# Cross-attention and FFN layers on one core: queries, gate biases, weight loads and slot reloads rearranged

## The chip, the core and the metric

The kernel runs on 1 core of one Trainium2 chip, as one launch. The time is that of the device in microseconds (us), the median of several runs. The engines are TensorE (PE), VectorE (DVE), ScalarE (ACT), GpSimd (POOL) and SyncE (SP), which here issues nearly all DMAs. They work side by side and are tied together by semaphores that the kernel sets and waits for by hand.

## The reference, cut to what matters

x is [16, 56, 512], the context ctx is [16, 1500, 512], all float32. Four stages, each added to x, each on the layer norm of x:

```
x = x + topk_gate(ln(x), ctx)     # per batch b and column d: the 34 largest of 56 channels of ctx[b, :56, d] ... choose paths
x = x + moe_ffn(ln(x))            # 16 experts, 2 of them per token, plus a shared expert
x = x + attend(ln(x), ctx)        # Q = t Wq + bq; K = ctx Wk + bk; softmax(Q K^T / sqrt(512)) ctx
x = x + lora_ffn(ln(x))           # base matrix, softmax gate less a threshold, 8 low-rank experts
```

In the third stage scores are (t Wq + bq)(ctx Wk + bk)^T. The kernel folds Wq Wk^T into one matrix (`mq`), so that a query is one product, q = t mq + bq Wk^T, and the term of bk is one number per token, `qbk` = t (Wq bk) + bq bk, which the maximum of the softmax needs. In the second stage each token adds gate-weighted biases: gates [17] times `eb3` [17, 512].

## The kernel before, in words

Tokens lie in T = 8 tiles of 128 rows; a tile holds two batches (2 x 56 rows used). `xnat` holds x, `normed` its layer norm, `xnT` the transpose. Context lies in four slots of 125 x 12 x 512 (3.07 MB each).

**Search (0 to 318 us).** For each of 16 batches the context is loaded into one of two slots (`next_ctx`, SP: it waits until PE has transposed batch b-2), turned by PE (`turn_ctx`), evicted by ACT (`evac`), and searched by DVE, PE and ACT in six half steps (`search` on each engine: DVE compares, PE sums, ACT copies the sums with `partial_copy`, PE counts, DVE halves the ladder). SP issues other loads between the context loads by the table `beside`: constants after batch 3, Wq, Wk, W_base, A_w after batches 8 to 11, B_w (`lora_b`, runs of 64 bytes) after 12, small ones after 13 and 14.

**Gates, first FFN's routing (318 to 427).** PE turns each normed tile (`ln_turn`) and between tiles multiplies it by the router matrix (`router`, lines 920 to 929): stationary is the 128 x 128 token tile, moving the 16 router columns. DVE takes the logits after the last one, and works out slots. Then `at_pos` (128 x 2048) and `at_block` are built, and PE multiplies them 16 times (line 962 on).

**Experts (427 to 514).** 22 blocks of 128 rows, bound by PE; not touched.

**Combine and queries (514 to 580).** POOL gathers the 16 expert rows (`gathered`). PE turns the gates, and `shared_out(t)` writes the shared expert's output and the gate bias of tile t to one of three banks (`OUT_BANK`, lines 943 to 951). DVE adds it (line 1652), adds the two gathered rows (line 1656), takes statistics (line 1659), and for each pair of tiles normalises (`pair_norm`) and multiplies by Wq bk from PSUM (`q_part`, line 1646), accumulating into `qbk`. PE turns the pair and makes its queries (`pair_turn`, `pair_q`), ACT evicts them with the bias (line 643). After the last, ACT spreads the first tile's queries over four row groups (`spread`, 16 copies, line 661, into `qr`, which shares its place with `mq`). SP loads the first four slots once all gathers have landed.

**Attention (580 to 850).** Eight tiles, two batches each, in two pairs of slots. For a tile: DVE turns 32 x 32 blocks (`block_turn`, 8 steps m), PE makes scores in row tiles (`score`), DVE and ACT the softmax, PE transposes the probabilities and makes the output in 48 matmuls (line 721), slot reloads are issued when the output is half done (`o_half`) and done (`o_done`). The last FFN of the tile before runs between (`tile_...`). Each tile's turned blocks for m 0 to 3 are made while the tile before is in its output, in DVE's program order ahead of that tile's addition.

The order of all this is written out by hand in each engine's program; each engine works in order.

Of the kernel before, what the change touches and what calls it, by code (L numbers as in the profile page):

```python
# [9 lines left out]
ALU = mybir.AluOpType  # L10
# [27 lines left out]
def bass_xattn_ffn_layers(nc, A, out):  # L38
# [32 lines left out]
    with ctx:  # L71
# [3 lines left out]
        def sem(name):  # L75
# [53 lines left out]
        qr = mq[:, :, :].rearrange("p k (c n) -> p k c n", c=QD)  # L129
# [8 lines left out]
        uv_rows = hsh[0:1, 1024:1024 + 2 * D].rearrange("p (m n) -> p m n", m=2)  # L138
        partial = [mq[:, :, :].rearrange("p k n -> p (k n)")[:, SPAD + P * n:SPAD + P * (n + 1)].bitcast(BF16) for n in range(2)]
# [3 lines left out]
        cand = sb("cand", [P, KD, C])  # L143
# [14 lines left out]
        lower = sb("lower", [P, GR * GR + T * E])  # L158
        reset = sb("reset", [P, KD * C])
        eb3 = sb("eb3", [E + 1, D])  # L160
        route = sb("route", [P, 2 * P + T * E + STEPS64 + NH + 2 + 2 * T])
# [10 lines left out]
        tabs = sb("tabs", [P, 5 * T * E])  # L172
# [25 lines left out]
        sel = [sb(f"sel{n}", [P, KD, C]) for n in range(2)]  # L198
        f1 = sb("f1", [P, KD, C])
        f2 = sb("f2", [P, KD, C])  # L200
# [21 lines left out]
        gateT = work[0:E + 1, 0:TOK]  # L222
# [5 lines left out]
            sel_ready flag_ready fb_tp_done fb_evac dve_fb dve_red pool_cr pool_over full_ready fsum_done  # L228
            fb_done wait_over act_over zeroed bias_loaded x_loaded const_loaded w_loaded tp_done tp_evac
# [5 lines left out]
            pool_bias experts_done o_half q_done q_evac qr_ready qbk_done qbk_ready block_turned  # L235
            s_done neg_bias exp_done pt_done pt_evac o_done o_added gl_done gl_copied exp9 w_ready hw_ready
            hwT_done hwT_evac fin_done fin_added stored last_var last_root last_ready last_turned last_xT_evac pre_dve pre_cc logits_exp stats_done dve_qb""".split()
# [14 lines left out]
        def _(sp):  # L252
# [43 lines left out]
            def small_weights():  # L296
                weights(rw[:, :, :], A["L0_ffn_router_w"].rearrange("(k p) n -> p k n", p=P))
                weights(eb3[0:E, :], A["L0_ffn_eb3"])
                weights(eb3[E:E + 1, :], row(A["L0_ffn_sb3"]))
# [18 lines left out]
            def next_ctx(b, p):  # L318
# [4 lines left out]
            beside = {3: constants,  # L323
                      8: lambda: weights(wq, A["L1_xattn_Wq"].rearrange("(k p) n -> p k n", p=P)),
                      9: lambda: weights(wk, A["L1_xattn_Wk"].rearrange("(k p) n -> p k n", p=P)),
                      10: lambda: weights(wb, A["L1_ffn_W_base"].rearrange("(k p) n -> p k n", p=P)),
                      11: lambda: weights(aw, A["L1_ffn_A_w"].rearrange("e r d -> (e r) d")),
                      12: lora_b, 13: small_weights, 14: row_weights}
# [41 lines left out]
            def cslot_load(b, n, h):  # L370
                ctx_part(b, slot[n], slice(h * SJ // 2, (h + 1) * SJ // 2), cslot_loaded[n])
# [3 lines left out]
            for n in range(4):  # L375
                if n == 2:
                    sp.wait_ge(s["combined"], T)
                for h in range(2):
                    cslot_load(n, n, h)
            with sp.Fori(0, T // 2 - 1) as i:  # L380
                for p in range(2):
                    for h in range(2):

                        sp.wait_ge(s[("o_half", "o_done")[h]], 2 * i + p + 1 + 2 * h)
                        for a in range(2):
                            cslot_load(4 * i + 2 * p + a + 4, 2 * p + a, h)
# [8 lines left out]
        def _(pool):  # L395
# [12 lines left out]
            def split(b, p):  # L408
                pool.wait_ge(s["sel_ready"], b + 1)
                pool.sem_inc(s["pool_over"], 1)  # L410
# [3 lines left out]
                pool.sem_inc(s["pool_over"], 1)  # L414
# [32 lines left out]
        def _(act):  # L447
# [128 lines left out]
            for h in range(2):  # L576
# [3 lines left out]
                ln_evac(1, range(4 * h, 4 * h + 4))  # L580

# [1268 lines left out]
```

## Time and profile before

| | us |
|---|---|
| runs | 849.04, 853.64, 855.26 (median 853.64) |
| the profiled execution | 851.47 |
| its span, first to last instruction | 849.7 |
| PE / DVE / ACT / POOL busy | 726.1 / 594.9 / 463.1 / 89.8 |
| DMA | 141.43 MB, mean 166 GB/s |

A row of the timeline gives start, duration, engine, line, operation, output<-inputs, shape and count, and in brackets the idle time before it and what ended it. A row of the windows gives busy time of PE, weight loads, DVE, ACT and POOL with counts, then the granted TensorE clock (1.00 is 2.4 GHz, 0.50 is 1.2 GHz), the DMA share and GB/s. A row of the chain gives start, duration and what the chain of work that ended last stood in. "issue" is time in which an engine waited for nothing that the profile shows.

### The profile page before, as it was taken

The numbers are of one execution on the slowest core, as the hardware profiler recorded it, in microseconds if no ns is written. First come the engines' busy times: TensorE is split into PE (matmuls) and PEld (weight loads), VectorE is DVE, ScalarE is ACT, GpSimd is POOL, SyncE is SP. The second block draws the span as 40 slices with busy tenths as digits, with TensorE's granted clock in tenths as the row PEclk, the third lists the DMA queues.
The fourth block names the chain that finished last, engine by engine and source line by source line (L and its number), as shares of the span: only waits on it lengthen the run. The fifth ranks groups of instructions, "written<-read, shape, count | busy, mean of one in ns | idle before, by whom it ended". The sixth has DMA issues, their size and how long they took to land.

```text
span 849.7 us, 19610 instructions
## 1 busy us (share of the span) xinstructions
PE 726.1 (85%) x7127; PEld 487.1 (57%) x7127; DVE 594.9 (70%) x1451; ACT 463.1 (55%) x851; POOL 89.8 (11%) x87
## 2 busy tenths in 40 slices
PE   3748889888889976789989999977799989999995
PEld 3647888777778864386544443664354445445442
DVE  3669999877988988765445555756468568669652
ACT  3748888777878862522055551225635636744721
POOL 2011112111121110000122204200000000000000
PEclk9979999999999997867999999999899999999998
DMA  8996767999897307990123425799298787788400
GB/s 201 213 227 154 180 170 194 226 202 211 175 199 184 74 2 217 310 335 6 50 81 134 148 100 161 210 221 227 69 230 197 176 214 190 181 208 219 139 12 12
DMA packets 51503, 141.43 MB, mean 166 GB/s; under 512 B 10410, under 2 KB 28506, under 8 KB 44941
## 3 DMA queue, kind: packets, MB, share of 16 engines
q1 hardware_dynamic: 47974, 130.72, 62.9%
q0 software_dynamic: 3040, 9.96, 4.1%
q8 instruction: 34, 0.56, 0.3%
q14 instruction: 23, 0.18, 0.1%
q10 hardware_dynamic: 432, 0.01, 0.0%
HBM read 130.97 MB, written 9.70 MB: 166 GB/s over the span
## 4 chain that ended last, share of the span: by engine, by line
PE 31%; DVE 22%; DMA 20%; issue 10%; ACT 10%; SPq 4%; POOL 2%; DVEq 0%; ACTq 0%; POOLq 0%
DMA slots<-in_ctx_dram 20%; PE bank L721 10%; PE banks L721 10%; ACT hsh L477 4%; PE bank L751 4%; DVE work L1671 4%; PE banks L743 2%; ACT slots L464 2%; SPq L257 2%; DVE st L1328 2%; DVE wbT L1232 2%; SPq L289 2%; POOL slots L431 2%; PE bank L975 2%; DVE hsh L1671 2%
## 5 line engine op out<-in xcount | busy, mean ns | idle before, releaser
L464 ACT ACTIVATE slots<-banks 128x500 f32<-128x500 f32 x192 | 112.8, 595 | 57.0 <-PE banks L743 50.3
L743 PE MATMUL banks<-ident,slots 125*128 125x125 f32 x768 | 117.7, 282 | 19.9 <-DMA slots<-in_ctx_dram 19.9
L1671 DVE STREAM_TRANSPOSE work<-slots 128x768 f32<-128x768 f32 x96 | 84.4, 942 | 35.0 <-DMA slots<-in_ctx_dram 33.2
L477 ACT ACTIVATE hsh<-slots,wbT 128x1500 bf16<-128x1500 f32 x64 | 99.1, 1549 | 0.0
L743 PEld LDWEIGHTS banks<-ident,slots 125*128 125x128 f32 x768 | 85.1, 147 | 21.5 <-issue 18.5
L751 PE MATMUL bank<-identb,mq 128*128 128x128 bf16 x1152 | 81.6, 222 | 5.3 <-DVE mq L1232 3.9
L721 PE MATMUL bank<-slots,xnT 125*64 125x512 f32 x384 | 85.4, 601 | 0.0
L661 ACT ACTIVATE mq<-normed 32x512 f32 (+1 forms) x128 | 80.2, 626 | 3.0
L751 PE MATMUL bank<-identb,wbT 128*128 128x128 bf16 x1152 | 80.6, 220 | 0.6 <-DVE wbT L1232 0.5
L721 PE MATMUL banks<-work,mq 32*64 32x384 f32 (+1 forms) x1536 | 71.7, 487 | 7.9 <-issue 4.6
L751 PEld LDWEIGHTS bank<-identb,mq 128*128 128x128 bf16 x1152 | 69.7, 99 | 7.4 <-issue 3.6
L751 PEld LDWEIGHTS bank<-identb,wbT 128*128 128x128 bf16 x1152 | 68.4, 98 | 1.7 <-DVE wbT L1232 1.1
L721 PEld LDWEIGHTS banks<-work,mq 32*64 32x64 f32 x1536 | 43.9, 134 | 30.5 <-issue 10.6
L721 PE MATMUL banks<-slots,normed 128*64 x198 | 56.2, 421 | 2.8 <-ACT normed L605 2.2
L721 PEld LDWEIGHTS bank<-slots,xnT 125*64 125x64 f32 x384 | 27.1, 139 | 52.3 <-issue 51.5
L1232 DVE TENSOR_SCALAR mq<-slots,ladder 128x1500 bf16<-128x1500 f32 x48 | 45.9, 998 | 7.3 <-ACT slots L464 6.6
L1232 DVE TENSOR_SCALAR mq<-slots,wbT 128x1500 bf16<-128x1500 f32 x48 | 46.3, 1007 | 3.8 <-ACT slots L464 3.2
L1232 DVE TENSOR_SCALAR wbT<-slots,wbT 128x1500 bf16<-128x1500 f32 x48 | 48.7, 1056 | 0.0
L1232 DVE TENSOR_SCALAR wbT<-slots,ladder 128x1500 bf16<-128x1500 f32 x48 | 48.7, 1056 | 0.0
L469 ACT ACTIVATE mq<-bank 128x256 bf16<-128x256 f32 x96 | 37.5, 390 | 14.2 <-PE bank L751 12.1
L721 PE MATMUL banks<-work,normed 128*64 128x256 f32 x176 | 44.4, 397 | 0.0
L760 PE MATMUL bank<-onesb,mq 128*128 128x1 bf16 x192 | 19.4, 171 | 27.7 <-ACT mq L469 26.7
(330 smaller groups left out, 1166.9 us busy)
## 6 DMA issues: line engine op xcount, KB each, us to landing
slots<-in_ctx_dram SPq DMA_DIRECT2D x14, 2464.0 KB
slots<-in_ctx_dram SPq DMA_DIRECT2D x16, 1344.0 KB
slots<-in_ctx_dram SPq DMA_DIRECT2D x16, 1120.0 KB
slots<-in_L_ffn_ew_dram SPq DMA_DIRECT2D x48, 256.0 KB, 5.0
slots<-in_ctx_dram SPq DMA_DIRECT2D x32, 224.0 KB
ys_rows<-xnT SPq DMA_DIRECT2D x22, 256.0 KB, 2.7
slots<-in_ctx_dram SPq DMA_DIRECT2D x14, 286.0 KB
slots<-in_ctx_dram SPq DMA_DIRECT2D x4, 896.0 KB
```

Of the source, the lines that this page charges most:

```text
L257: sp.dma_start(dst[rows], src[rows]).then_inc(loaded, 16)
L289: sp.dma_start(dst, src).then_inc(s["w_loaded"], 16)
L464: act.activation(ctxT[p][:, g // SG, (g % SG) * GW:(g % SG + 1) * GW], bank[m % 4][:, 0:GW], ACT.Copy).then_inc(s["tp_evac"], 1)
L469: act.activation(partial[hp % 2], bank[4 + hp % 2][:, 0:2 * P], ACT.Copy).then_inc(s["partial_ready"], 1)
L477: act.activation(signs, ctxT[p][:, k, :], ACT.Sign, bias=edge[p][:, k:k + 1], scale=1.0, accum_out=past_edge[p][:, k:k + 1]).then_inc(s["p ...
L661: ins = act.activation(qr[QR * r:QR * (r + 1), :, c, :].unsqueeze(1), qT[QR * c:QR * (c + 1), g, :, p * P:(p + 1) * P], ACT.Copy)
L721: return pe.matmul(o, l, r, start=first, stop=last)
L743: ins = pe.transpose(bank[m % 4][:, q * SP:(q + 1) * SP], slot[p][0:SP, 4 * (g % SG) + q, (g // SG) * P:(g // SG + 1) * P], ident[0:SP, 0:SP])
L751: ins = pe.matmul(bank[4 + h][:, j * P:(j + 1) * P], above[2 * h + j][:, q * P:(q + 1) * P], identb[:, :], start=q == 0, stop=q == SJ - 1)
L760: ins = pe.matmul(bank[6 + h][:, j:j + 1], partial[h][:, j * P:(j + 1) * P], onesb[:, 0:1], start=True, stop=True)
L1232: dve.tensor_scalar(above[k][:, 0:S], ctxT[p][:, k, :], ladder[p][:, k, w:w + 1], None, ALU.is_gt).then_inc(s["cmp_done"], 1)
L1671: dve.transpose(turned[2 * (m % 4) + a], lines).then_inc(s["block_turned"], 1)
```

## The change

Five edits, on all engines:

1. SP: Wq, Wk, A_w, B_w, W_base are issued after the context of batch 15, in that order; the small weights after batch 12. `eb3` is loaded four times, at rows 0, 32, 64, 96 (8 DMAs for 2).
2. ACT in the search: the copy of the sums comes ahead of both evictions.
3. Routing: logits are made transposed (stationary the router matrix, moving 256 tokens), evicted by ACT as 16 x 512, and turned back. `at_block` comes ahead of `at_pos`, which is made in four pieces; PE starts with the first.
4. Combine: gate biases of four tiles are made by four matmuls in the four row tiles of PE, ahead of the shared output; every tile has a bank of its own (no wait on `y_added`). `qbk` is made by PE from the turned pair instead of by DVE. `qr` has a place of its own, so spreads stand between the evictions of queries.
5. Attention: slots are reloaded in thirds (`o_third`, `o_two_thirds`, `o_done`); PE's loop over tiles 2 to 5 is unrolled.

```diff
-            beside = {3: constants,
-                      8: lambda: weights(wq, ...), 9: ... wk ..., 10: ... wb ..., 11: ... aw ...,
-                      12: lora_b, 13: small_weights, 14: row_weights}
+            beside = {3: constants, 12: small_weights, 14: row_weights, B - 1: matrices}
...
                 for hp in range(HALVES):
+                    partial_copy(b, hp)
...
-                        evac(b + 1, 1 - p, 2 * hp)
-                    partial_copy(b, hp)
-                    if not last:
-                        evac(b + 1, 1 - p, 2 * hp + 1)
+                        for m in (2 * hp, 2 * hp + 1):
+                            evac(b + 1, 1 - p, m)
...
+            def route_pair(g):
+                pe.wait_ge(s["lnT_evac"], T + 2 * g + 2)
+                    ins = mm(bank[ROUTE_BANK[g // 2]][0:E, 2 * P * (g % 2):2 * P * (g % 2 + 1)], rw[:, k, :],
+                             xnT[:, k, 2 * g * P:2 * (g + 1) * P], k == 0, k == KD - 1)
+            for h in range(2):
+                ln_turn(1, range(4 * h, 4 * h + 4))
+                for g in (2 * h, 2 * h + 1):
+                    route_pair(g)
+                route_turn(h)
...
+            for c in range(0, 2 * T, 4):
+                dve.tensor_tensor(at_pos[:, c:c + 4], ...).then_inc(s["slots_ready"], 1)
...
+            def gate_bias(h):
+                for r in range(QD):
+                    lanes = slice(QR * r, QR * r + E + 1)
+                    mm(bank[4 * h + r], gateT[lanes, h * P:(h + 1) * P], eb3[lanes, :], True, False)
...
+            def pair_qbk(g, place):
+                for a in range(2):
+                    for k in range(KD):
+                        ins = mm(place[:, a:a + 1], xT[:, k, a * P:(a + 1) * P], uv[:, 0, k:k + 1], k == 0, k == KD - 1)
+            for g in range(T // 2):
+                pair_turn(g, 2 * g)
+                if g < 3:
+                    shared_out(5 + g)
+                if g == 3:
+                    pair_qbk(g, bank[0][:, 2 * g:2 * g + 2])
+                pair_q(g, 2 * g, range(KD))
+                if g == 0:
+                    pe.wait_ge(s["q_evac"], KD - 1)
+                if g < 3:
+                    pair_qbk(g, bank[0][:, 2 * g:2 * g + 2])
...
-                    dve.scalar_tensor_tensor(out=q_part, in0=normed[:, t, :], scalar=1.0, in1=bank[5], ..., accum_out=qbk[:, t:t + 1])
...
+            for g in range(T // 2):
+                pair_xT(g, 2 * g)
+                pair_q(g, qT[:, g], 2 * g, (0, 1))
+                if g < T // 2 - 1:
+                    pair_root(g + 1)
+                if g > 0:
+                    spread(0, bass.ds(0, 1), 0, g - 1)
+                pair_q(g, qT[:, g], 2 * g, (2, 3))
...
-                    if j == SJ // 2 - 1:
-                        ins.then_inc(s["o_half"], 1)
+                    if j in (3, 7):
+                        ins.then_inc(s[("o_third", "o_two_thirds")[j // 4]], 1)
-            with pe.Fori(1, T // 2 - 1) as i:
+            for i in range(1, T // 2 - 1):
```

On SP, at the end of the search, before: the context of batches 12 (the first four rows) and 13 with the B_w load between; `slots` is the context.

```order
L257 DMA slots<-in_ctx_dram 112x512
L257 DMA slots<-in_ctx_dram 13x512
L257 DMA slots<-in_ctx_dram 112x5632
L257 DMA slots<-in_ctx_dram 13x5632
L289 DMA work<-in_L_ffn_B_w_dram 128x8x16 x4
L257 DMA slots<-in_ctx_dram 112x512
```

And now, from the context of batch 15 on:

```order
L263 DMA slots<-in_ctx_dram 112x512
L263 DMA slots<-in_ctx_dram 13x512
L263 DMA slots<-in_ctx_dram 112x5632
L263 DMA slots<-in_ctx_dram 13x5632
L295 DMA work<-in_L_xattn_Wq_dram 128x4x512
L295 DMA work<-in_L_xattn_Wk_dram 128x4x512
L295 DMA work<-in_L_ffn_A_w_dram 128x512
L295 DMA work<-in_L_ffn_B_w_dram 128x8x16 x4
L295 DMA work<-in_L_ffn_W_base_dram 128x4x512
```

All matrices stand directly behind the last context load; none stands between two context loads any more.

On PE, at the start of the combine, before (`hsh` is the shared expert's hidden layer, `eb` the biases, `mq` the query matrix, `uv` Wq bk):

```order
L1032 MATMUL bank<-ident,cand 17x128 x8
L721 MATMUL bank<-ident,uv 128x128 x4
L721 MATMUL banks<-work,hsh 128x512 x2
L721 MATMUL banks<-eb,work 128x512
L721 MATMUL bank<-work,hsh 128x512 x2
L721 MATMUL bank<-eb,work 128x512
```

And now, up to the second pair's turn:

```order
L729 MATMUL bank<-ident,small 17x128 x8
L729 MATMUL banks<-eb,work 128x512 x4
L729 MATMUL banks<-work,hsh 128x512 x8
L729 MATMUL bank<-eb,work 128x512 x4
L729 MATMUL bank<-work,hsh 128x512 x2
L1065 MATMUL banks<-ident,normed 128x128 x8
L729 MATMUL bank<-work,hsh 128x512 x2
L729 MATMUL banks<-xnT,mq 128x4x56 x16
L729 MATMUL banks<-uv,xnT 128x1 x8
L1065 MATMUL banks<-ident,normed 128x128 x8
```

The eight bias matmuls now stand in two groups of four, and eight one-column matmuls follow the queries of each pair (for the last pair they stand ahead of them).

## Rows read from the trace of the kernel before

**Rows 1.** The page: the chain that ended last, shares by engine.
```profile
PE 31%; DVE 22%; DMA 20%; issue 10%; ACT 10%; SPq 4%; POOL 2%; DVEq 0%; ACTq 0%; POOLq 0%
```
**Rows 2.** Timeline of SP, DMA issues during the search.
```profile
75.49 68.09 SPq L257 DMA_DIRECT2D slots<-in_ctx_dram  x20
143.63 0.40 SPq L289 DMA_DIRECT2D work<-in_L_xattn_Wq_dram  x1
158.37 1.59 SPq L257 DMA_DIRECT2D slots<-in_ctx_dram  x4
...
196.41 1.59 SPq L257 DMA_DIRECT2D slots<-in_ctx_dram  x4
...
218.22 15.77 SPq L289 DMA_DIRECT2D work<-in_L_ffn_B_w_dram  x4
...
269.87 1.58 SPq L257 DMA_DIRECT2D slots<-in_ctx_dram  x4
```
**Rows 3.** Windows during the search.
```profile
60.00:93.00 33.00, 29.36 (x405) 26.38 (x403) 28.67 (x81) 28.03 (x52) 7.04 (x5) 1.00 0.65 152
90.00:92.00 2.00, 2.00 (x30) 1.80 (x26) 1.88 (x6) 2.00 (x4) 0.00 (x0) 1.00 0.01 0
```
**Rows 4.** The chain in order of time, its DMA pieces in the search.
```profile
143.18 17.43 DMA slots<-in_ctx_dram
...
177.31 22.32 DMA slots<-in_ctx_dram
...
235.50 17.74 DMA slots<-in_ctx_dram
```
**Rows 5.** Waits from 95 to 128 us (total, times, longest).
```profile
DVE okay L1262 <- PE bank L760: 0.3, 1, 0.3
```
**Rows 6.** Timeline and one window of the routing.
```profile
384.07 5.14 PE L721 MATMUL banks<-rw,xnT 128*128 128x16 f32 x24
389.27 0.27 DVE L1473 TENSOR_TENSOR sel<-banks,rb_bc 128x128 f32<-128x128 f32 x1 [12.16 <-issue]
404.14 2.29 DVE L1550 TENSOR_TENSOR normed<-tabs,route 128x2048 f32<-128x2048 f32 x1
```
```profile
388.00:389.00 1.00, 1.00 (x6) 1.00 (x7) 0.00 (x0) 0.00 (x0) 0.00 (x0) 0.50 0.00 0
```
**Rows 7.** Timeline: slot matmuls, and the combine.
```profile
407.80 3.66 PE L721 MATMUL bank<-normed 128*128 128x22 f32 x31
518.69 1.12 PE L721 MATMUL banks<-eb,work 17*128 17x512 f32 x2
529.93 0.68 DVE L1646 SCALAR_TENSOR_TENSOR work<-normed,bank 128x512 f32<-128x512 f32 x1
535.46 6.32 PE L721 MATMUL bank<-xnT,mq 128*128 128x224 f32 x32
542.41 0.17 DVE L1638 RECIPROCAL lnr<-lns 128x2 f32<-128x2 f32 x1 [4.00 <-ACT lns L631]
```
**Rows 8.** Timeline: the start of the attention.
```profile
573.02 5.28 DVE L1671 STREAM_TRANSPOSE work<-slots 128x768 f32<-128x768 f32 x6 [4.94 <-DMA slots<-in_ctx_dram]
577.35 7.15 ACT L661 ACTIVATE mq<-normed 32x512 f32<-32x512 f32 x11
580.08 4.16 PE L721 MATMUL banks<-work,mq 32*64 32x384 f32 x96 [3.27 <-DVE hsh L1671]
```
**Rows 9.** Chain and timeline in the attention.
```profile
586.16 3.02 issue
...
635.00 10.48 PE bank L721 x48
...
699.51 10.48 PE bank L721 x48
```
```profile
671.57 5.27 DVE L1671 STREAM_TRANSPOSE work<-slots 128x768 f32<-128x768 f32 x6 [5.48 <-DMA slots<-in_ctx_dram]
677.25 3.19 PE L721 MATMUL banks<-work,mq 32*64 32x384 f32 x73
```

More of the change, by code:

```diff
@@ L142, in bass_xattn_ffn_layers @@
         tail = wbT[:, :, :].rearrange("p k n -> p (k n)")[:, SPAD:]
-        cand = sb("cand", [P, KD, C])
+        small_sizes = [KD * C] * 6 + [GR * GR + T * E, 2 * P + T * E + STEPS64 + NH + 2 + 2 * T, 5 * T * E]
+        small = sb("small", [P, sum(small_sizes)])
+        small_at = [sum(small_sizes[:n]) for n in range(len(small_sizes))]
+        parts = [small[:, a:a + n] for a, n in zip(small_at, small_sizes)]
+        qr = small[:, 0:KD * D].rearrange("p (k c n) -> p k c n", k=KD, c=QD)
+        cand = parts[0].rearrange("p (k c) -> p k c", k=KD)
         ladder = [sb("ladder", [P, KD, 16]), tail[:, KD * C:KD * C + KD * 16].rearrange("p (k n) -> p k n", k=KD)]
@@ L377, in _ @@
                     sp.wait_ge(s["combined"], T)
-                for h in range(2):
+                for h in range(3):
                     cslot_load(n, n, h)
@@ L381, in _ @@
                 for p in range(2):
-                    for h in range(2):
-                        sp.wait_ge(s[("o_half", "o_done")[h]], 2 * i + p + 1 + 2 * h)
+                    for h in range(3):
+                        sp.wait_ge(s[("o_third", "o_two_thirds", "o_done")[h]], 2 * i + p + (3 if h == 2 else 1))
                         for a in range(2):
@@ L626, in _ @@
                 act.wait_ge(s["gateT_done"], h + 1)
-                act.activation(gateT[:, 512 * h:512 * (h + 1)], bank[5 + h][0:E + 1, :], ACT.Copy).then_inc(s["gateT_evac"], 1)
+                act.activation(gateT[:, h * P:(h + 1) * P], bank[5 + h][:, 0:P], ACT.Copy).then_inc(s["gateT_evac"], 1)
             def pair_root(g):
@@ L683, in attention @@
                     tile_root(pair - 1)
+                if not first:
                     tile_xT(pair - 1)
+                if not first:
                     tile_exp(pair - 1)
+                if not first:
                     tile_hwT(pair - 1)
@@ L699, in attention @@
                         spread(pair + 1, g, p, c)
-            act.wait_ge(s["q_evac"], T // 2 * KD)
-            for c in range(QD):
-                spread(0, bass.ds(0, 1), 0, c)
+            pair_root(0)
+            for g in range(T // 2):
[3 more added lines that the diff above has]
+                    pair_root(g + 1)
+                if g == 1:
+                    act.wait_ge(s["q_evac"], KD)
+                if g > 0:
+                    spread(0, bass.ds(0, 1), 0, g - 1)
+                pair_q(g, qT[:, g], 2 * g, (2, 3))
+            spread(0, bass.ds(0, 1), 0, QD - 1)
             attention(0, bass.ds(0, 1), 1, first=True)
@@ L721, in mm, with ln_turn @@
                 return pe.matmul(o, l, r, start=first, stop=last)
-            def ln_turn(stage, beside=None):
-                for t in range(T):
+            def ln_turn(stage, tiles=range(T)):
+                for t in tiles:
                     pe.wait_ge(s["ln_ready"], stage * T + t + 1)
@@ L1047, in pair_turn @@
+            pe.wait_ge(s["gateT_evac"], 1)
+            gate_bias(0)
+            for t in range(4):
+                shared_out(t)
+            pe.wait_ge(s["gateT_evac"], 2)
+            gate_bias(1)
+            shared_out(4)
+            def pair_turn(g, first):
+                for a in range(2):
+                    pe.wait_ge(s["ln_ready"], 2 * T + 2 * g + a + 1)
                     for k in range(KD):
-                        ins = pe.transpose(bank[1 + t % 2][:, k * P:(k + 1) * P], normed[:, t, k * P:(k + 1) * P], ident[:, :])
+                        ins = pe.transpose(bank[first + a][:, k * P:(k + 1) * P], normed[:, 2 * g + a, k * P:(k + 1) * P], ident[:, :])
```

206 lines of the change are left out of this document (83 added, 123 removed).

## Prediction

> **What bounds the kernel now.** I read the page's chain first, then the windows stage by stage, then SP's timeline, then the timeline around each edit. The chain [rows 1] has no single owner: PE 31%, DVE 22%, DMA 20%. The stages follow each other, so what each edit is worth is read in its own stage and the gains add.
>
> In the search a batch costs 16.6 us: SP issued five context loads from 75.49 to 143.6 [rows 2], one each 16.6 us. A window of two batches holds 29.4 us of PE, 28.7 of DVE, 28.0 of ACT in 33, with the DMA share at 0.65 [rows 3]: three engines nearly full, DMA with room. A load issued near 75.5 is over before 90 (the window 90 to 92 moves nothing [rows 3]; the one before it is the tail), so it lands some 13.5 us after its issue, and 16.6 are there. That room goes once a weight stands behind a load. The load of batch 8, with Wq (1 MB) behind it, stood in the chain until 143.18 + 17.43 = 160.6, 18.5 us after its issue at 142.0 (1.6 us ahead of Wq); that of batch 10 until 177.31 + 22.32 = 199.6 [rows 2, 4]. The last load was issued at 269.87; from 142.0 seven batches at 16.6 would give 258.0. So the weights cost the search 11.9 us.
>
> In the routing PE is the wait: DVE stood 12.16 us until the logits at 389.27, while PE alternated turns and router matmuls; the last 24 took 5.14 us, at a granted clock of 0.50, 1.2 GHz [rows 6].
>
> In the combine, two things are to be seen. DVE waits for ACT's root 4.0 us in front of two of the pairs [rows 7], since ACT stands at the queries of the pair before. And the first scores start at 580.08, though the context had landed at 572.8 and the first two of DVE's block turns (0.94 each) were done at 574.9 [rows 8]. The row names DVE's turns into hsh, but PE's first score needs only the first step. What came last was ACT: its spreads start at 577.35, 7.15/11 = 0.65 each, and four of them end at 579.9.
>
> In the attention a tile costs 30.4 us of PE. The output of tile 1 ended at 635.00 + 10.48 = 645.5, the next tile's scores at 677.25 started 31.8 later, and the output of tile 3 ended at 710.0, 32.7 on [rows 9]. Each of these two is late because DVE waited for the reload (5.48 us until 671.57 [rows 9]), turned its blocks for 7 us, and only then added the output. Over 30.4, the two tiles lose 1.4 and 2.3: 3.7 us. Later tiles run at about 30.5.
>
> **The change, part by part.**
>
> *Weights last.* The 11.9 us go. Two charges come back. The small weights stand behind the load of batch 12 instead of 13: the load of batch 13 landed at 235.50 + 17.74 = 253.2 [rows 4], 19.2 us after its issue at 234.0, but it also met the tail of B_w, whose issue blocked SP 15.77 us [rows 2]. Without that tail I take 17 us, a stall of 0.5; the ends are 0 and 2.6. The other is large: behind the load of batch 15 stand Wq, Wk and A_w at once, 2.35 MB. The rows say that 1 MB behind a load delays it by 18.5 - 13.5 = 5 us; at that rate it lands 13.5 + 2.35 x 5 = 25.3 us after issue, a stall of 8.7. B_w comes later (its issue blocks) and I count nothing for it, as no stall followed it in the trace. The ends are 0, if what stands behind does not matter, and 30, if all of it is served with the load (three times 5, 1.2 and the 15.8 of B_w on top of 13.5, less 16.6, is 29). That all matrices land in time for PE is safe: by these figures 47 us after 259, at 306, and they are used after 318. Net: -11.9 + 0.5 + 8.7 = -2.7.
>
> The Trainium skill (DMA: Bandwidth & Descriptors, "Queues, rings and completion order") says that each DMA engine consumes the descriptors of a queue in ring order. By it a load would not wait for what stands behind it, and the charge of 8.7 would be 0; the row of batch 8 speaks against that, its 18.5 us against 13.5. I go by the row, and keep the rule's outcome as a rival.
>
> *Copy ahead of the evictions.* The sums reach PE up to 0.5 us sooner in four of six half steps. But DVE waited for the counts only once in 33 us, 0.3 us [rows 5]: 0 to 0.3 per two batches. I take -0.5 for the whole, ends -2.5 and +2 (ACT, 28 of 33 busy, does two evictions later).
>
> *Routing.* Before: 64 router passes of 0.21 = 13.7 us on PE at the low clock. Now 32 of 256 columns; a pass of 448 columns took 0.75 us at that clock in the matmuls that follow, so 0.43 each, 13.7 again, but dense, and the clock rose to 2.4 GHz in those dense matmuls 5 us after they began. Walked through: turns of four tiles end at 372.7, two pairs of logits at 378.6, ACT's copy 379.3; ACT's root for the second half now stands behind that copy (380 instead of 374.9), so DVE's second norm comes 5 us later, turns end at 382.5, the second pairs at 385.9, copy and turn back 387.1, logits at DVE 387.4: -1.9. If the clock stays low it is 393.7, +4.4; if it were high all through, -5. The pieces of at_pos: 2.29 us [rows 6] ran ahead of the 3.9 us of slot matmuls; now PE starts after 0.6 of it, but it is busy with the shared expert until 406.5: -1.2 of the 1.6 that it could start earlier. Together -3.1.
>
> *Combine.* DVE loses 8 x (0.68 + 0.4) of q_part [rows 7] and 8.0 of waits on ACT; PE becomes the owner. From 515.5: two bias groups, each 2 passes of 0.56 [rows 7] if the four row tiles run side by side, 1.1 (as the scores do: 96 passes in 4.16 us, 0.04 each [rows 8]), 4.5 if one after another; eight shared outputs at 1.9; four turns at 1.1; queries 4 x 6.1 [rows 7]; qbk 4 x 16 passes. Of these the nearest row is 128 x 128 with 22 columns, 3.66/31 = 0.12 each [rows 7], so 1.9 a pair, at most 3.2 by the query passes of 0.2. Sum 2.2 + 15.2 + 4.4 + 24.4 + 7.6 = 53.8, and waits for the first norm (1.8) and the last eviction (1.1): queries end at 572.2. That is just ahead of the context, which nothing here moves (gathers on POOL and 31 us of DMA from 541). Behind DVE's norm of the last pair stands only shared_out(7), at about 555; no wait results. Three of four spread groups are done by then, so the first score starts at 574.9: -5.2. The bound: with serial biases (+6.8) and dear qbk (+5.2) PE ends near 582, +2; the other end -6.7, as DVE's turns 5 to 8 then don't wait for scores either.
>
> *Thirds.* The reload starts when 16 of 48 output matmuls are done, not 24: 8 x 0.22 = 1.75 us sooner. The first late tile had DVE free at 646.3 against 645.5; that goes. The second keeps about 0.4 us. -3.3 of the 3.7; ends -3.7 and -1. Four more DMA issues per tile at 0.33 on SP are hidden, SP being idle.
>
> **Sum.** -2.7 - 0.5 - 3.1 - 5.2 - 3.3 = -14.8. On the profiled execution's 851.5 this gives 836.7. That execution was 2.2 below the median of the runs, in whose terms it is 838.8. I say 838.
>
> **The rivals.**
>
> *Ring order* (the last load is not delayed by the matrices): 8.7 more go, 829. For it: loads with small things behind them show no stall. Against it: 18.5 and 23.5 us of landing with 1 MB behind.
>
> *PE owns the combine, and the routing stays at the low clock*: scores start at 580 again (+5.2) and the logits are 4.4 late (+6.3): 850 with both, 844 with one. For it: PE's sum ends 2.7 us before it decides, and the clock was 0.50 from 367 to 394. Against it: dense columns raised the clock within 5 us each time.
>
> *The last load waits for everything behind it*: the stall is 29 instead of 8.7, +20.3, 859, slower than before. It decides once B_w and W_base are served together with the context. Against it: the load of batch 12 had B_w behind it and the next two loads were issued in step.
>
> *Unrolled code*: PE stood 3.02 us on "issue" in the first tile [rows 9]. If each of the four tiles that had been a loop meets one: +12, 850. Against it: tiles 1, 6 and 7 were written out too and show no such stop.
>
> **Chances.** Forecast 0.48; ring order 0.15; PE or the clock 0.17 (two thirds of it one of them alone, near 844); everything behind 0.06; code 0.06; the rest spread between 838 and 850, 0.08. A change of 1% (8.5 us) is about what a measurement tells. Faster by more than that, below 845.1: 0.48 + 0.15 + 0.11 + 0.04 = 0.78. Within 1%: 0.19. Slower: 0.03. The range, 824 to 850, holds the forecast (830 to 843 alone), ring order, PE or clock, and leaves out about 0.15.
>
> **What would show it.** SP's issues of context loads in step at 16.6 us until the last near 259; PE then idle at its transposes for batch 15 for about 8 us, ended by DMA. Logits at DVE some 5 us before where they'd be by the search alone. First scores 2 us after the context lands, no ACT wait. Output ends 30.4 apart from tile 1 on. I'm wrong in kind if the search is over more than 8 us or less than 0 sooner, or if PE's queries end after the context has landed.

## The result and the profile after

| | before, us | changed, us |
|---|---|---|
| median of 3 runs | 853.64 | 824.35 (822.60 to 828.58) |
| the profiled execution, its span | 851.47, 849.7 | 824.35, 822.5 |
| PE / DVE / ACT busy | 726.1 / 594.9 / 463.1 | 719.3 / 587.6 / 457.9 |

The ratio is 0.9678, interval 0.9595 to 0.9760: 29 us less. I had said 838, with 824 to 850 as the range: right in sign, and inside the range by 0.35 us, but with half the gain. Which steps were short is the subject here.

The page's chain, shares by engine, of the changed kernel:

```profile
PE 51%; DVE 23%; issue 10%; ACT 9%; DMA 5%; SPq 1%; DVEq 0%; POOL 0%; ACTq 0%; POOLq 0%
```

Against [rows 1], the DMA share fell from 20 to 5% and PE's rose from 31 to 51%: in this execution most waits for transfers are off the path (in the other traces of kernels with this change the share is 2 to 15%).

I read the stages off the timelines of both kernels at the same events, and did so again for a second execution of the changed kernel (the run `after_again` below). Each entry is the length of a stage in us.

| stage, from one event to the next | before | changed | changed, again | difference | my forecast |
|---|---|---|---|---|---|
| start to PE's last counts of the search | 317.8 | 307.0 | 303.5 | -10.8, -14.3 | -3.2 |
| to the logits on DVE | 71.5 | 66.6 | 67.1 | -4.9, -4.4 | -1.9 |
| to the first expert matmul | 38.9 | 42.0 | 41.8 | +3.1, +2.9 | -1.2 |
| to the combine's first matmul | 85.9 | 84.2 | 84.2 | -1.7 | 0 |
| to the first scores | 66.0 | 61.4 | 61.5 | -4.6, -4.5 | -5.2 |
| to the end of the first output | 35.0 | 30.2 | 32.0 | -4.8, -3.0 | 0 |
| to the end of the eighth output | 216.9 | 213.8 | 214.1 | -3.1, -2.8 | -3.3 |
| to the end | 17.7 | 17.3 | 16.5 | -0.4, -1.2 | 0 |

One trace per column is thin evidence for a single stage. The run `copy_first` below has the program of before in everything behind the search, and its stages are not those of the first column: 71.1, 40.8, 84.2, 68.8, 34.9, 220.3, 17.6. So the 1.7 us of the experts are no gain, the 3 us that seem lost ahead of the experts are 1.2 against this trace, and the combine (-7.4) and the attention (-6.5) come out larger than the table has them.

Two stages carry the miss, the search and the first tile. The routing is a third case: it won more than I said at the logits and gave most of it back right after.

**Search.** SP's context loads from batch 4 on, the last one and what stands behind it, in the timeline of the changed kernel, and the chain's only large DMA piece in the search:

```profile
77.00 131.74 SPq L263 DMA_DIRECT2D slots<-in_ctx_dram  x36
...
255.82 1.58 SPq L263 DMA_DIRECT2D slots<-in_ctx_dram  x4
257.45 0.40 SPq L295 DMA_DIRECT2D work<-in_L_xattn_Wq_dram  x1
257.89 0.67 SPq L295 DMA_DIRECT2D work<-in_L_xattn_Wk_dram  x1
258.60 7.80 SPq L295 DMA_DIRECT2D work<-in_L_ffn_A_w_dram  x1
266.44 15.65 SPq L295 DMA_DIRECT2D work<-in_L_ffn_B_w_dram  x4
```
```profile
257.01 18.87 DMA slots<-in_ctx_dram
```

From 77.00 to 255.82 there are eleven batches, 16.26 us each; batches 4 to 8 of before took (142.0 - 75.49)/4 = 16.63 each. The last load landed at 275.9, 20.1 us after its issue; I had worked out 25.3. PE stopped 2.6 us there, not 8.7.

**Routing.** PE's timeline from the second turns on, and three windows (clock in the third column from the right):

```profile
366.87 2.02 PE L738 MATMUL bank<-ident,normed 128*128 128x128 f32 x16 [0.47 <-DVE normed L1473]
368.82 3.63 PE L729 MATMUL banks<-xnT,rw 128*16 128x256 f32 x16
...
373.48 6.28 PE L729 MATMUL banks<-xnT,work 128*128 128x448 f32 x16
383.79 0.80 PE L729 MATMUL bank<-small 128*128 128x128 f32 x2 [4.04 <-DVEq L1547]
...
385.10 5.56 PE L729 MATMUL banks<-xnT,work 128*128 128x448 f32 x8
```
```profile
367.00:370.00 3.00, 3.00 (x22) 2.12 (x23) 1.18 (x3) 2.06 (x4) 0.00 (x0) 1.00 1.05 404
379.00:382.00 3.00, 0.76 (x3) 0.03 (x1) 2.76 (x17) 0.69 (x1) 0.00 (x0) 1.00 0.00 0
...
385.00:388.00 3.00, 3.00 (x7) 1.59 (x6) 2.45 (x10) 0.00 (x0) 0.00 (x0) 0.50 0.00 0
```

The clock was 0.50 (1.2 GHz) from 357 to 360 and 1.00 (2.4 GHz) from 363 on, behind the first dense router matmuls; before, it was 0.50 until the logits [rows 6]. PE then had the first shared matmuls done early, stood 4.0 us for DVE's ranking, and went on at 0.50: 8 passes of 448 columns in 5.56 us, against 3.17 at full clock.

**Combine and first tile.** The end of PE's queries and the first scores, and the clock there:

```profile
546.34 1.84 PE L729 MATMUL banks<-uv,xnT 128*128 128x1 f32 x16
548.05 1.07 PE L1065 MATMUL bank<-ident,normed 128*128 128x128 f32 x8
549.86 3.31 PE L729 MATMUL banks<-uv,xnT 128*128 128x1 f32 x16 [0.74 <-ACT xnT L646]
553.03 8.25 PE L729 MATMUL bank<-xnT,mq 128*128 128x224 f32 x32
561.21 4.09 PE L729 MATMUL banks<-work,small 32*64 32x384 f32 x92
```
```profile
551.00:557.00 6.00, 6.00 (x22) 5.64 (x22) 3.35 (x5) 0.47 (x1) 0.00 (x0) 0.50 1.05 257
```
```profile
553.88 5.28 DVE L1684 STREAM_TRANSPOSE work<-slots 128x768 f32<-128x768 f32 x6 [0.45 <-DMA slots<-in_ctx_dram]
```

The 16 one-column passes of a pair take 1.84 us; I had taken 1.9. But those of the last pair, and its queries, ran at 0.79 and then 0.50 until 557: 3.31 and 8.25 for 1.84 and 6.2. So PE, not the context, set the first scores in this execution. The context had landed by 553.9, 27.4 us after the first slot load; before it was 31.9, and in `after_again` 32.1, at 555.6, 2.6 us before PE's last query. Even there the scores started the moment the queries were done, as in seven of the nine other traces with this combine (0.91 us after them in `fill`, 3.12 in `spreads_last`).

### The profile page after: what moved, and what is told of

Read it like the earlier page. It is cut to its first block, busy times and chain, and to the rows that moved or that the text cites. A ratio compares the mean times of both kernels' runs of the same rounds, so it can differ in the third digit from the quotient of the medians.

```text
span 822.5 us, 19687 instructions
## 1 busy us (share of the span) xinstructions
PE 719.3 (87%) x7167; PEld 480.8 (58%) x7167; DVE 587.6 (71%) x1438; ACT 457.9 (56%) x853; POOL 89.3 (11%) x87
## 4 chain that ended last, share of the span: by engine, by line
PE 51%; DVE 23%; issue 10%; ACT 9%; DMA 5%; SPq 1%; DVEq 0%; POOL 0%; ACTq 0%; POOLq 0%
PE bank L729 20%; PE banks L729 18%; DMA slots<-in_ctx_dram 4%; PE bank L757 4%; DVE wbT L1254 4%; ACT hsh L486 3%; DVE mq L1254 3%; ACT slots L473 2%; DVE st L1350 2%; PE banks L749 2%; PE bank L1155 2%; PE bank L993 2%; DVE hsh L1684 1%; PE bank L738 1%; ACT mq L478 1%
## 5 line engine op out<-in xcount | busy, mean ns | idle before, releaser
L749 PE MATMUL banks<-ident,slots 125*128 125x125 f32 x768 | 114.8, 277 | 16.8 <-DMA slots<-in_ctx_dram 16.8
L473 ACT ACTIVATE slots<-banks 128x500 f32<-128x500 f32 x192 | 103.6, 608 | 13.5 <-PE banks L749 13.3
L749 PEld LDWEIGHTS banks<-ident,slots 125*128 125x128 f32 x768 | 82.6, 144 | 17.8 <-issue 13.3
L729 PE MATMUL bank<-slots,xnT 125*64 125x512 f32 x384 | 84.2, 594 | 0.0
L657 ACT ACTIVATE small<-normed 32x512 f32 (+1 forms) x128 | 80.2, 627 | 2.9
L729 PE MATMUL banks<-work,small 32*64 32x384 f32 (+1 forms) x1536 | 69.8, 479 | 0.4 <-issue 0.4
L729 PE MATMUL banks<-slots,normed 128*64 x198 | 54.5, 411 | 2.8 <-ACT normed L615 2.2
L729 PEld LDWEIGHTS banks<-work,small 32*64 32x64 f32 x1536 | 43.5, 131 | 20.9 <-issue 6.9
L729 PE MATMUL banks<-work,normed 128*64 128x256 f32 x176 | 42.7, 386 | 0.0
L446 POOL TENSOR_TENSOR xnat<-xnat,work 128x512 f32 (+1 forms) x8 | 10.2, 1273 | 275.9 <-DVE work L1695 275.9
```

The costliest lines, as they stand in the source:

```text
L473: act.activation(ctxT[p][:, g // SG, (g % SG) * GW:(g % SG + 1) * GW], bank[m % 4][:, 0:GW], ACT.Copy).then_inc(s["tp_evac"], 1)
L657: ins = act.activation(qr[QR * r:QR * (r + 1), :, c, :].unsqueeze(1), qT[QR * c:QR * (c + 1), g, :, p * P:(p + 1) * P], ACT.Copy)
L729: return pe.matmul(o, l, r, start=first, stop=last)
L749: ins = pe.transpose(bank[m % 4][:, q * SP:(q + 1) * SP], slot[p][0:SP, 4 * (g % SG) + q, (g // SG) * P:(g // SG + 1) * P], ident[0:SP, 0:SP])
```

## The experiments

Twelve runs (one of them the changed kernel again), in three groups, each group with the kernel before on the same chip (medians 852.27, 846.65 and 848.68). The intervals of the ratios are some 0.6 to 1.0% wide to a side (0.4 in the first two runs, which have ten executions each), so where less is at stake the verdict rests on the stages of the trace.

### Weights last, alone (`weights_last`)

```diff
 # in the kernel before
-            beside = {3: constants, 8: wq, 9: wk, 10: wb, 11: aw, 12: lora_b, 13: small_weights, 14: row_weights}
+            beside = {3: constants, 12: small_weights, 14: row_weights, B - 1: matrices}
```

> The kernel before with edit 1 alone but for eb3 (all matrices behind the last context load, small weights behind batch 12). Theory A (the weights cost the search 11.5 us, and a load with all of them behind it loses 3.3 as the changed kernel's trace shows): 8.2 us less than before, near 845. Theory B (my forecast's terms: 11.9 less, 0.5 and 8.7 back): 2.7 less, 851. In its trace the last context load lands 20 (A) or 25 us (B) after its issue.

841.89, ratio 0.9899 (0.9863 to 0.9935): 8.6 us less by the ratio, 5.5 to 11.7 by the interval. The profiled execution took 847.68, so its trace is read for the search alone. The last counts came at 307.4, 10.4 sooner than before; the pitch stayed at 16.57, and PE had no wait for any load from batch 4 on. Theory A holds, and it was even cheap: the same queue behind the load cost nothing here. My forecast for this edit, -2.7, is outside the interval.

### The copy first, alone (`copy_first`)

```diff
 # in the kernel before, ACT's search
+                    partial_copy(b, hp)
                     if not last:
-                        evac(b + 1, 1 - p, 2 * hp)
-                    partial_copy(b, hp)
-                    if not last:
-                        evac(b + 1, 1 - p, 2 * hp + 1)
+                        for m in (2 * hp, 2 * hp + 1):
+                            evac(b + 1, 1 - p, m)
```

> The kernel before with edit 2 alone (ACT copies the sums ahead of both evictions). Theory A: the batch goes from 16.63 to 16.26 us, so 0.37 us in each batch that no load holds up, some 8 of 15: 3 us less, 850.6. Theory B (my forecast): DVE waits only once in two batches, so 0.5 less, 853. The pitch of the context loads from batch 4 to 8 tells: 16.26 or 16.6.

848.43, ratio 0.9946 (0.9904 to 0.9989): 4.6 us less by the ratio, in an interval that lies just below 1. The last counts came at 311.7, 6.1 sooner; PE still stood 7.7 us for loads, with the weights in their old places. The pitch from batch 4 to 8 was (140.0 - 74.9)/4 = 16.3, so theory A is right and B is out. On top of the weights the edit is worth 3.9: the counts came at 307.4 in `weights_last` and at 303.5 in `after_again`, neither with a stop for the last load.

Why it shortens a batch shows in PE's waits for the copy (total, times, longest), over the four batches from batch 4 on, before and in `copy_first`:

```profile
PE bank L760 <- ACT mq L469: 6.2, 18, 0.4
```
```profile
PE bank L759 <- ACT mq L469: 3.6, 13, 0.3
```

2.6 us less in four batches, of which 1.4 are in the pitch. I had read DVE's waits only. The chain, which I had not read for this, has ACT too. Its shares by line from 93 to 126 us, first of the kernel before, then of the changed one:

```profile
by line: issue 31.5%; ACT hsh L477 14.5%; DVE wbT L1232 10.3%; PE bank L751 9.5%; DVE mq L1232 7.8%; ACT slots L464 6.2%; PE banks L743 5.3%; DVE okay L1262 2.9%; ACT mq L469 2.7%; DVE wbT L1274 2.6%; DVE wbT L1214 1.4%; PE bank L760 1.3%; 
```
```profile
by line: issue 31.1%; DVE mq L1254 13.2%; DVE wbT L1254 12.4%; PE bank L757 8.9%; ACT hsh L486 8.6%; ACT slots L473 4.3%; PE banks L749 3.9%; DVE wbT L1296 3.5%; DVE okay L1284 3.4%; ACT mq L478 1.4%; DVE wbT L1236 1.3%; PE bank L766 1.3%; 
```

Before, ACT's signs, evictions and copies (hsh, slots, mq) made up 14.5 + 6.2 + 2.7 = 23.4% of the chain; now 14.3%. The path ran through ACT's copies at several places (0.41 us at 100.49 and again at 108.66), though DVE's own list of waits showed 0.3 us [rows 5]. The share itself is a weak sign: in `copy_first` the chain of this window goes back from a context load, through the transposes and their evictions, and ACT has the larger part of it although the batch is shorter.

### What the last load pays for what stands behind it (`matrices_held`, `one_behind`, `bw_held`, `after_again`)

```diff
 # matrices_held
             def matrices():
+                sp.wait_ge(ctx_loaded[1], T * CTX_LOADS * 16)
                 weights(wq, ...)
 # one_behind: the same wait between wq and wk
 # bw_held: the same wait ahead of lora_b, with wb moved ahead of it
```

> The changed kernel, SP waits until the last context load has landed before it issues the matrices. If what stands behind a load takes part of its bandwidth: it lands 13.5 us after issue instead of 20.1, PE's stop of 3.3 us goes, 3.3 less than the changed kernel, 821 against 824. If a load is served in ring order and was late for another reason: no change. If the matrices then come too late (issued near 270, 15.7 us of blocked issue for B_w): PE waits for them after the search, up to 10 us more.

> The changed kernel with Wq (1 MB) directly behind the last context load, the rest held until it has landed. If delay grows with the bytes behind and then levels off: landing 18.5 us after issue as for batch 8 in the kernel before, stop near 1.9, total 1.4 below the changed kernel. In ring order: 13.5, like with nothing behind.

> The changed kernel with Wq, Wk, A_w and W_base (3.3 MB) directly behind the last context load, and only B_w, in runs of 64 bytes, held until it has landed. Ring order (what stands behind costs nothing, B_w's descriptors do): landing 17.5 us after issue as with nothing behind, search over 3.1 us sooner than in the changed kernel, counts at 303.9. Sharing by bytes: 3.3 MB behind costs more than the 2.35 of the changed kernel, landing after 20 us or later.

> The changed kernel once more, beside the next three. Is the stop of 2.6 us before the last batch's transposes its own? Theory A (B_w's descriptors behind the load delay it): the stop is there again, 2 to 3.5 us. Theory B (chance of this execution): it is gone, as in the kernel before with the weights last, where the same queue stood behind the load and PE did not stop. First scores 61.4 us after the combine's first matmul, first output 30.2 later.

| run | median | ratio | behind the load | SP's release after its issue | PE's stop |
|---|---|---|---|---|---|
| matrices_held | 824.95 | 0.9699 (0.9638 to 0.9761) | nothing | 17.55 | none |
| one_behind | 823.29 | 0.9696 (0.9628 to 0.9763) | Wq | 17.15 | none |
| bw_held | 828.80 | 0.9757 (0.9680 to 0.9834) | 3.3 MB, no B_w | 18.4 | 0.9 |
| after_again | 823.66 | 0.9702 (0.9625 to 0.9779) | all | not shown | none |

First, this load with nothing behind it landed 17.5 us after its issue, not 13.5. SP issued it at 256.34 and went on at 273.89:

```profile
256.34 1.58 SPq L263 DMA_DIRECT2D slots<-in_ctx_dram  x4
273.89 0.40 SPq L295 DMA_DIRECT2D work<-in_L_xattn_Wq_dram  x1
```

Second, 1 MB behind it cost nothing (17.15). The windows (last two columns: DMA share, GB/s) say why, for `matrices_held`, then for `one_behind`, then for the profiled execution of the changed kernel:

```profile
256.00:269.00 13.00, 11.76 (x162) 10.48 (x161) 12.20 (x31) 10.25 (x22) 2.22 (x2) 1.00 0.94 229
269.00:272.00 3.00, 2.71 (x43) 2.48 (x40) 2.82 (x14) 3.00 (x6) 0.00 (x0) 1.00 0.15 30
272.00:275.00 3.00, 2.67 (x38) 2.27 (x36) 2.70 (x9) 1.93 (x5) 0.13 (x1) 1.00 0.16 4
```
```profile
256.00:269.00 13.00, 11.77 (x164) 10.54 (x163) 12.21 (x30) 10.25 (x22) 2.22 (x2) 1.00 1.01 241
269.00:272.00 3.00, 2.71 (x42) 2.48 (x40) 2.82 (x14) 3.00 (x6) 0.00 (x0) 1.00 0.63 65
272.00:275.00 3.00, 2.71 (x41) 2.48 (x38) 2.71 (x9) 1.82 (x6) 0.27 (x1) 1.00 0.92 271
```
```profile
256.00:269.00 13.00, 11.98 (x168) 10.93 (x169) 12.21 (x31) 10.25 (x20) 2.22 (x2) 1.00 0.98 232
269.00:272.00 3.00, 2.72 (x39) 2.46 (x37) 2.82 (x14) 3.00 (x7) 0.00 (x0) 1.00 0.83 87
272.00:275.00 3.00, 1.16 (x17) 0.77 (x14) 2.71 (x9) 1.40 (x5) 0.66 (x1) 1.00 0.90 111
```

In all three some 3.0 to 3.1 MB, the context and little else, moved until 269 (13 us at 229 to 241 GB/s). Most of Wq followed from 272 on (271 GB/s in `one_behind`, 4 in `matrices_held`). So what stood behind this load did not share its bandwidth: it was served after it. By the Trainium skill (DMA: Bandwidth & Descriptors, "Queues, rings and completion order") the engines consume a queue in ring order; these windows agree, and the charge of 8.7 that I had put against this rule was wrong.

What is left is the tail, from 269 to the landing, and it varies. How much of it shows as a stop depends on the room between issue and need. That room is 17.6 us in the changed kernel (landed after 20.2 with a stop of 2.6, after 18.5 with 0.9), not the 16.6 of one batch that I had taken, so 17.5 just fits. In the profiled execution the 6 us after 269 ran at 87 and 111 GB/s with busy DMA engines and PE stopped 2.6 us; in `after_again`, with the same queue, 272 to 275 ran at 347 GB/s and PE did not stop. In the ten traces with two or more matrices behind the load, the stop was 0 four times and 0.6 to 2.6 six times, 0.7 on average. `bw_held` shows that it comes without B_w too (0.9), so B_w's descriptors are not needed for it. Nor are matrices: in `bw_held` the load of batch 12, with the small weights behind it, landed 20.6 us after its issue (a stop of 3.0), and in `halves` that of batch 8, with nothing behind it until the next context, 18.7 after (1.0). What makes the tail slow in one execution and not in the next stays open.

Holding the matrices back gained nothing that the total shows (ratios 0.9699 and 0.9696 against 0.9678 and 0.9702 for the changed kernel).

### A filler for PE's stop in the routing (`fill`)

```diff
-            def shared_hidden(n):
+            def shared_hidden(n, ms=(0, 1)):
...
             shared_hidden(0)
+            shared_hidden(1, (1,))
             pe.wait_ge(s["picked_ready"], 1)
...
-            shared_hidden(1)
+            shared_hidden(1, (0,))
```

> The changed kernel with one half (8 passes of 448 columns) of the shared expert's second hidden group moved ahead of the rank matmuls, where PE stood 4.0 us and its clock then fell to 0.50. If that low clock is what gives back the routing's gain (3 us of 4.1): the experts start 2.5 to 3 us sooner, 821.5 against 824. If DVE's chain decides the experts' start: no change.

821.05, ratio 0.9673 (0.9598 to 0.9747). From the last counts to the first expert matmul 105.9 us, against 108.6 and 108.9 for the changed kernel: 2.8 sooner. The clock now stays up through PE's rank matmuls:

```profile
381.00:384.00 3.00, 1.95 (x11) 1.04 (x9) 1.94 (x7) 0.00 (x0) 0.00 (x0) 1.00 0.00 0
384.00:387.00 3.00, 3.00 (x11) 1.41 (x9) 2.54 (x11) 0.00 (x0) 0.00 (x0) 1.00 0.00 0
```

The stop of 4.04 went to 1.05, and the rank matmuls and the 8 passes behind them ran at 1.00 (3.25 us for 5.56). But a wait of 2.71 for at_pos appeared later, and the clock fell behind that one. So the low clock after PE's stop is what made this stage longer than it need be, and a stop that is left moves it on. Less of it arrives: the experts took 85.9 instead of 84.2. That is not this edit's doing, as `matrices_held` and `bw_held` have 85.8 and 85.9 without it, but it leaves 1.3 us at the combine's first matmul, and single traces of kernels without the edit differ there by 3 (191.1 to 194.2 us from the last counts; 191.7 here).

### The last pair's qbk behind the scores (`qbk_late`, `fill_qbk_last`)

```diff
-                if g == 3:
-                    pair_qbk(g, bank[0][:, 2 * g:2 * g + 2])
 # PE's first attention tile; qbk_late: behind the fourth score step, fill_qbk_last: behind the eighth (with fill's edit)
+                        pair_qbk(3, bank[5][:, 0:2])
 # DVE adds the bias to columns 6 and 7 behind its fifth block turn (qbk_late), or at the maxima (fill_qbk_last)
```

> The changed kernel, the last pair's q times bk moved from ahead of its queries to behind the fourth score step, into a bank of its own. If PE owns the end of the combine: first scores 3.3 us sooner by the 16 passes, and up to 2 more if the clock stays at 1.00 without them, so near 557, and DVE's block turns (7.1 for eight, from the context's landing at 553.9) set the rest: 3 to 4 us less, 820.5. If the context's landing or the turns decide: under 1 us.

> The changed kernel with half of the second hidden group ahead of the rank matmuls (2.6 us less by itself), and the last pair's q times bk behind all eight score steps, where DVE is at the maxima and PE stands 4.5 us, so that DVE does not wait for it as it did with the product behind the fourth step. The first scores come 3.4 us sooner, but DVE's turns start when the context lands; if the landing decides, 0 to 1 us on top of 2.6, so 821 to 820; if PE, up to 3 more, 818.

`qbk_late`: 824.02, ratio 0.9713 (0.9641 to 0.9785). The first scores came 58.0 us after the combine's first matmul instead of 61.4, yet the first output ended 94.3 after it, against 91.6 and 93.5: nothing gained. DVE waited for my moved product in the middle of its turns, and PE's 16 passes stood between two score steps:

```profile
561.71 2.08 PE L729 MATMUL bank<-uv,xnT 128*128 128x1 f32 x16
```
```profile
563.82 0.22 DVE L1743 TENSOR_SCALAR qbk<-bank,bqk 128x2 f32<-128x2 f32 x1 [3.24 <-PE bank L729]
```

`fill_qbk_last` has it where both have room: 822.37, ratio 0.9753 (0.9665 to 0.9840), the first output 91.2 us after the combine's start. Here most score steps wait 0.17 us for DVE's turns, which run from the landing on without a gap (549.06 to 562.9 for eight steps): up to there the landing and DVE own the path. Then PE stood 1.0 us inside the eighth step, and DVE waited 3.5 us for its scores. In its own group it is the fastest, 3.0 us ahead of `loop_back`, but neither it nor `fill` is separated from the changed kernel by the intervals.

### Halves, the loop, the spreads (`halves`, `loop_back`, `spreads_last`)

```diff
 # halves: in the changed kernel, the reload of before
-                    if j in (3, 7):
-                        ins.then_inc(s[("o_third", "o_two_thirds")[j // 4]], 1)
+                    if j == SJ // 2 - 1:
+                        ins.then_inc(s["o_third"], 1)
 # loop_back
-            for i in range(1, T // 2 - 1):
+            with pe.Fori(1, T // 2 - 1) as i:
 # spreads_last: no spread between query evictions, all 16 behind the last
-                if g > 0:
-                    spread(0, bass.ds(0, 1), 0, g - 1)
```

> The changed kernel with its slots reloaded in halves again. If the thirds are what the attention gained: the seven outputs after the first take 217 us or more (216.9 before, 213.8 and 214.1 changed), total 3.3 us more, 827. If the gain came from the unrolled loop or from elsewhere: no change.

> The changed kernel with PE's loop over tiles 2 to 5 as a loop again. If the written-out code costs stops for code (0.4 to 1 us each in the chain of the changed kernel), the loop is 1 to 3 us faster; if the loop cost more at its turns, slower by as much; my forecast counted nothing.

> The changed kernel with all 16 spreads of the first tile behind the last query eviction. If the spreads held the first tile of the kernel before: the first scores wait for four of them (2.6 us) and the seventh score step for all 16, 10.4 us after the last eviction at 562.2, so scores end near 575.5 instead of 573.6, 2 to 3 us more in all. If PE's stop in the first tile of before was only for code: under 1 us.

`halves`: 828.86, ratio 0.9804 (0.9722 to 0.9886); the seven outputs took 219.2 us against 213.8 and 214.1; all ten traces with thirds have 213.7 to 216.3. DVE's wait for reloads from 592 us on, for before, changed and halves (total, times, longest):

```profile
DVE work L1671 <- DMA slots<-in_ctx_dram: 28.2, 6, 5.6
```
```profile
DVE work L1684 <- DMA slots<-in_ctx_dram: 17.7, 6, 3.6
```
```profile
DVE work L1684 <- DMA slots<-in_ctx_dram: 30.7, 6, 6.3
```

The thirds take 10 us off DVE's waits, and 3 to 5 of them were on the path. My term holds by the stage; the totals of this group do not separate the two (828.86 against 825.41 for `loop_back`).

`loop_back`: 825.41, ratio 0.9774 (0.9696 to 0.9851); the seven outputs took 215.6. No gain and no loss that shows, as the nine traces with thirds and written-out code have 213.7 to 216.3. The rival of the unrolled code is out.

`spreads_last`: 827.13, ratio 0.9819 (0.9717 to 0.9922); first scores 64.7 us after the combine's start (61.4 changed) with this wait in front, and the first output 97.6 after it (91.2 to 94.3 in the traces with the spreads between):

```profile
560.37 6.66 PE L727 MATMUL banks<-work,small 32*64 32x384 f32 x90 [3.12 <-ACT small L657]
```

So the spreads between the evictions are worth 3 us at the first scores. In the trace of before the scores started 3.27 us after the last query [rows 8], here 3.12, and with the spreads between not at all. The gain inside the first tile is not theirs. In three traces with the old program (before, `weights_last`, `copy_first`) PE stopped 3.02, 3.20 and 2.94 us at the same instruction, behind the eighth pass of the fifth score step, with no semaphore wait there; with the new program the stop stands at another instruction, in the eighth step, 0.3 to 1.9 us long (0.95 in the profiled execution), and in `after_again` and `fill` there is none:

```profile
589.18 4.91 PE L721 MATMUL banks<-work,mq 32*64 32x384 f32 x81 [3.02 <-issue]
```
```profile
572.06 1.52 PE L729 MATMUL banks<-hsh,small 32*64 32x348 f32 x26 [0.95 <-issue]
```

A stop tied to a place in the program and not to an event could be the fetching of code; no run here shows what it is. The old stop is followed by a low clock (0.68 from 588 to 590, 0.50 to 592), which lengthens the scores behind it.

## Why the prediction was right, and where it was not

The direction holds, but that the total falls inside the range is luck in part: the forecast proper (830 to 843) missed it, and two of my own signs of being wrong in kind came true. The search was over 10.8 us sooner, where I had set 8 as the limit, and PE's queries ended at 561.3, 7.4 us after the context was there. "First scores 2 us after the context lands" fell with the second.

**Weights last** (forecast -2.7, measured -10.4 in the search alone). The 11.9 us that go were right (less 1.7 of a later start, 77.18 against 75.49). The failing step is "a load lands some 13.5 us after its issue", and with it "1 MB behind a load delays it by 5 us". I took the window without traffic (90 to 92) for the landing and set the load of batch 8, 18.5, against it. A bare load lands after 17.5; in `matrices_held` traffic ended by 272, 1.9 before SP went on. Of my 5 us per MB, 1.0 is left, and `one_behind` measured none. The room of 16.6 was short too: it is 17.6. With 17.5 and 17.6 ring order gives no stop at all in place of my 8.7 (0.7 measured on average, 2.6 in the profiled execution), and this rival should have been the forecast: 829 by its own working.

The weights had cost before by standing ahead of the next context load, not behind one. With 1 MB in each batch the queue had 4.07 MB to move in 16.6 us, which is 245 GB/s. From 142 to 216 it moved 211, with a DMA share of 0.99, so such a batch takes 19.3; SP's issues there were 16.4, 17.8, 20.3 and 20.2 apart. That the place ahead is what cost is worked out from these rows, not tested by itself.

**Copy ahead of the evictions** (-0.5; measured alone -6.1 in the search and -4.6 in the total, -3.9 on top of the weights). The step that failed is "DVE waited for the counts only once". I asked only the engine that needs the result at the end. The copy gates PE's counts, the evictions gate PE's transposes, and PE waited for the copy 18 times in four batches, 6.2 us in all. The end of my own range for it, -2.5, was too narrow as well.

**Routing** (-3.1; measured -4.9 at the logits and +3.1 after, and -1.7 in the experts, which no edit touches; against `copy_first` -4.5, +1.2 and 0). The sum, about -3.4 either way, was right by luck. The logits came earlier than walked through, as the clock rose in the router matmuls themselves. Then the rule that I had used myself, that the clock follows what PE did before, worked against the change: a PE that is done sooner stands longer before DVE's ranking. The -1.2 of at_pos is not to be seen: x_rows were 24.1 us behind the logits, 22.3 before.

**Combine** (-5.2; -4.6 and -4.5, -7.4 against `copy_first`). Near in size, with the wrong owner at the end. I had the queries done 58.1 us after the first matmul and the scores 2.7 later, by the context. The queries were done after 61.4 (62.7 before), and the scores followed at once. So 3.3 of the 4.6 us are the spreads, as `spreads_last` confirms, and 1.3 are all the rest; two of my errors met, PE's sum 3.3 too short and a wait for the context that did not come. The single terms held (biases of four tiles 1.14, one pair's qbk 1.84, queries 6.2). Missing were 3.5 us of low clock on the last pair, and a landing 4.5 us quicker than before in this execution. The bound of my range was added up wrongly as well: 572.2 + 6.8 + 5.2 is 584, not 582.

**First tile** (0; -4.8 and -3.0). Not in my sum at all, and the -4.8 is the far end: the eight other traces with the changed first tile have 31.8 to 32.9 us for it, against 34.9 to 35.2 with the old program. I had seen the 3.02 us of "issue" [rows 9] and used it only as a rival, a stop that unrolling would multiply. It was there already, and in the rewritten program it is elsewhere and shorter; why is not shown.

**Thirds** (-3.3; -3.1 and -2.8 in place, and +3 to +5 when undone). Right.

Of the rivals, ring order was right in its mechanism; a low clock did appear, after the logits and not before them; the last load waiting for everything and the unrolled code are out.

## What to carry to other kernels

Before a transfer's slack is spent, measure the bare landing by what waits for it, not by where traffic ends; here a waiting SP gave 17.5 us where the windows seemed to say 13.5. Measure the room the same way, from a stop and the landing that ended it. A transfer that is only needed later goes behind the last urgent one of its queue: it costs what stands after it, hardly what stands before. To price a reordering on one engine, read the waits of every engine, and the chain, through one period, since the final consumer's list of waits shows only the last link. Wherever PE is made to finish sooner, look at the stop that this opens and at the clock behind it.

## What the runs showed of the hardware

- The same instructions at TensorE's two clock levels, 2.4 and 1.2 GHz: 16 one-column passes took 1.84 us at 1.00 and 3.31 in a stretch at 0.79 and then 0.50; 8 passes of 448 columns took 3.17 us at 1.00 and 5.56 in a stretch that was mostly at 0.50. Each fall followed a stop or a stretch of thin work on PE (4.0 us idle; the one-column passes and turns with 0.7 us idle).
- A queue moved 3.1 MB of context at 229 to 241 GB/s and did not mix in the 1 MB issued 1.6 us later. From issue to landing such a load took 17.15 us with 1 MB behind it, 17.5 and 18.7 with nothing, and 18.5 and 20.2 with two or more matrices.
- The issue of B_w in runs of 64 bytes blocked SP for 13.4 to 15.8 us while a context load ahead of it was under way, and for 6.9 to 8.9 us when SP had waited for that load's landing.
